# GpSimd's low-half passes: six moved to VectorE, 13 waits on named VectorE blocks, and a new order of steps

## The chip, the cores and the metric

One Trainium2 chip; the program runs on 8 of its cores at once, each on its own 512 tokens. The metric is the device time in microseconds of the slowest core. A core has five engines with instruction queues of their own, which run in order and wait for each other by semaphores: TensorE (matrix products), VectorE and ScalarE (elementwise work), GpSimd (elementwise work) and SyncE (here it starts the DMA transfers).

## The reference

The layer norm of the tokens feeds a state-space (SSM) block and a feed-forward block, and both are added to the tokens. `x` is (4, 1024, 256).

```python
xn = layernorm(x)                                   # over 256
out = x + ssm(xn) + ffn(xn)

def ssm(h):                                         # 32 heads of 64, 8 groups, state 32
    z, xBC, dt = split((h @ W_in + b_in) * mup)     # 2048, 2560, 32 columns
    xBC = silu(causal_conv(xBC, conv_w, 4 taps) + conv_b)
    x, B, C = split(xBC)                            # 2048, 8*32, 8*32
    dt = softplus(dt + dt_bias)
    state_t = exp(-dt_t * exp(A_log)) * state_(t-1) + dt_t * x_t (outer) B_t
    y = (state_t . C_t + D * x) * silu(z)
    y = y * rsqrt(mean(y*y in each of 8 groups) + eps) * norm_w
    return y @ W_out + b_out

def ffn(h):                                         # a shared expert of 704, 8 experts of 176, 2 chosen
    gate, up = h @ W_gate_up
    hidden = silu(gate) * up                        # weighted by the router's choice
    return hidden @ W_down
```

## The kernel before

Each core computes its 512 tokens (four chunks of 128) and, for the state that enters them, the same convolution inputs of the 512 tokens before. Each fp32 factor of a large product is split into two fp16 halves, high = fp16(w * s) and low = fp16(w * s - high), with a scale s taken from a Gram product; a product is then three matrix products (high x high, low x high, high x low: lines 606 to 608, helper `pairs`). The weights come in pieces: 4 of the x columns (`WX`), 4 of gate and up (`WGU`), 4 of down (`WDOWN`), 4 of z (`WZ`).

The low half of a piece is made in one of two ways. In the step "high" ScalarE makes the high half in one pass (L1023) and VectorE the low half in one pass with the scale inside (step "low", L1439, `scalar_tensor_tensor`). In the step "split" ScalarE first scales the raw piece in place (L1019), then copies it to fp16 (L1021), and GpSimd subtracts (step "split low", L1267, `tensor_tensor`). The raw gate and up pieces 1 and 2 lie in the memory of the down weights (`wd_h`, `wd_l`), the raw down weights in that of the x weights, and the convolution's silu later writes over these (`xbc`).

The middle of the program is one list, `MAIN`, of (step, number) pairs. Every engine walks through the whole list and issues its own part of each step, so the list sets the order on each queue, and semaphores set the rest. The steps that matter here:

- "feed" p and "own" p: TensorE projects two blocks of 128 columns of the tokens before, or of the own ones; ScalarE moves each out of PSUM twice (L1048, L1049) into the convolution's buffers. GpSimd keeps or puts in the 3 columns at their edges ("ends", L1293, and pads, L1304).
- "conv" p and "own conv" p: VectorE's three taps on two blocks, six instructions of 128x512 (`conv_taps`, L1539). Both operands are in SBUF. "silu" and "own silu" are ScalarE's.
- "experts" n: TensorE's gate and up products of 128 hidden columns and the row of router weights; "inner" n: VectorE's two operations on them (L1636, L1642), each with one operand in PSUM; "hidden high" n: ScalarE's fp16 copy; "hidden low" n: GpSimd's subtraction (L1310); "down" n: TensorE's down product, which waits for it. VectorE's inner n waits for the hidden low n - 2.
- "scale" j (after "gram", "norms", "spread"): the power of two by which piece set j is scaled; GpSimd takes one root in it ("largest").
- "take small", "route" and "dt": the router and the step sizes, some 45 small VectorE operations; "weigh b": 8 products out of PSUM (L1588); "states": TensorE's state of the tokens before.
- "take cum": VectorE's copy of the decay rows, with which the scan over the own tokens can start. The scan has 32 steps; the z products stand in it at the places of `Z_AT`.

The waits on low halves are on one counter for each set: an expert block that needs piece i waits for i + 1 passes.

Of the kernel before, what the change touches and what calls it, by code (L numbers as in the profile page):

```python
# [98 lines left out]
def place(k):  # L99
# [8 lines left out]
    ("scale", WGU), ("small", 0), ("take small", 0), ("largest", WGU), ("ends", 0), ("high", (WGU, 0)), ("exp", 0),
    ("feed", 1), ("feed", 2), ("low", (WGU, 0)), ("route", 0), ("gram", WDOWN), ("experts", 0), ("silu", 0),
    ("conv", 1), ("norms", WDOWN), ("inner", 0), ("ends", 1), ("conv", 2), ("split", (WGU, 1)), ("hidden high", 0),  # L110
    ("silu", 1), ("experts", 1), ("inner", 1), ("turn", 0), ("spread", WDOWN), ("split", (WGU, 2)),
    ("hidden high", 1), ("experts", 2), ("feed", 3), ("scale", WDOWN), ("hidden low", 0), ("ends", 2),
    ("largest", WDOWN), ("split low", (WGU, 1)), ("dt", 0), ("inner", 2), ("feed", 4), ("hidden high", 2),
    ("turn", 1), ("split", (WDOWN, 0)), ("split low", (WGU, 2)), ("hidden low", 1), ("hidden low", 2), ("ends", 3),
    ("split low", (WDOWN, 0)), ("conv", 3), ("tail", 0), ("take tail", 0), ("experts", 3), ("inner", 3),
    ("two banks", 0), ("tail decay", 0), ("split low", (WDOWN, 1)), ("hidden low", 3), ("ends", 4), ("hidden low", 4),
# [1794 lines left out]
```

## Time and profile before

| what | value |
| --- | --- |
| median of 3 runs | 356.93 us (356.77 to 357.65) |
| the profiled execution | 356.72 us, its span 354.8 us on the slowest core (347.9 to 354.8 over the eight) |
| busy time in the span | TensorE 301.3, VectorE 267.5, ScalarE 209.5, GpSimd 126.4 us |
| the chain that ended last | TensorE 41 %, VectorE 37 %, DMA 7 %, issue 6 %, ScalarE 5 % |

An engine counts as busy from the start to the end of each instruction, also while that instruction stands for something inside. Times in the rows below are from the start of the span.

### The profile page before, as it was taken

How to read it: one execution, taken by the hardware profiler on the slowest of the kernel's cores; microseconds unless marked ns; L12 is line 12 of the kernel's file. 1: busy time of each engine (PE TensorE's matmuls, PEld its weight loads, DVE VectorE, ACT ScalarE, POOL GpSimd, SP SyncE). 2: the span in 40 equal slices, each digit the busy share in tenths (PEclk: the TensorE clock that was granted, in tenths of full speed). 3: DMA queues.
4: the chain of work that ended last, by engine and by line, in shares of the span. 5: the costliest groups of instructions: out<-in, count | busy, mean ns of one | idle time of the engine just before them, and what ended most of it. 6: DMA issues, size and time to landing. Idle time of an engine off the chain costs nothing.

```text
span 354.8 us, 6296 instructions; the slowest of 8 cores (347.9 to 354.8 us)
## 1 busy us (share of the span) xinstructions
PE 301.3 (85%) x2423; PEld 196.0 (55%) x2423; DVE 267.5 (75%) x473; ACT 209.5 (59%) x381; POOL 126.4 (36%) x115
## 2 busy tenths in 40 slices
PE   0746996926989999997996889999797999999996
PEld 0614852515444555443442345999594878647785
DVE  2178299899897358999999954878999754785443
ACT  1276289824889996966784725547474366974000
POOL 2135502654521409564314315333543231333200
PEclk9966998975899999999999969999998999999999
DMA  7995330000000000010000027105510100000001
GB/s 182 329 333 165 106 147 0 0 1 2 0 0 3 2 0 3 3 59 0 2 0 1 0 61 267 49 14 118 181 32 0 31 25 9 2 0 1 0 2 59
DMA packets 8157, 19.41 MB, mean 55 GB/s; under 512 B 1024, under 2 KB 5728, under 8 KB 7232
## 3 DMA queue, kind: packets, MB, share of 16 engines
q1 hardware_dynamic: 8128, 19.01, 16.9%
q8 instruction: 19, 0.31, 0.4%
q14 instruction: 10, 0.08, 0.1%
HBM read 17.96 MB, written 1.05 MB: 54 GB/s over the span
## 4 chain that ended last, share of the span: by engine, by line
PE 41%; DVE 37%; DMA 7%; issue 6%; ACT 5%; SPq 2%; DVEq 0%; POOL 0%; ACTq 0%; POOLq 0%
DVE late L1539 12%; PE bank L990 8%; DMA xbc<-w_gu 7%; DVE arena L1539 6%; PE bank L606 4%; PE bank L608 4%; PE bank L607 4%; PE bank L850 4%; PE bank L839 3%; PE bank L656 2%; PE bank L811 2%; DVE arena L1636 2%; DVE gu_l L1796 2%; PE bank L793 1%; DVE xbc L1738 1%
## 5 line engine op out<-in xcount | busy, mean ns | idle before, releaser
L1539 DVE SCALAR_TENSOR_TENSOR arena<-arena,parm 128x512 f32<-128x512 f32 x45 | 36.3, 853 | 4.8 <-ACT arena L1049 3.8
L1539 DVE SCALAR_TENSOR_TENSOR late<-arena,parm,late 128x512 f32<-128x512 f32 x42 | 37.2, 932 | 1.9 <-ACT late L1049 1.9
L1189 ACT ACTIVATE late<-bank,da 128x128 f32<-128x128 f32 x64 | 17.6, 383 | 23.2 <-PE bank L802 23.2
L1048 ACT ACTIVATE arena<-bank,ev_bias,ev_scale 128x512 f32<-128x512 f32 x29 | 22.7, 781 | 12.9 <-PE bank L608 8.3
L606 PE MATMUL bank<-xh,gu_h 128*128 128x512 f16 (+1 forms) x68 | 28.4, 418 | 1.3 <-ACT arena L1049 0.7
L990 PE MATMUL bank<-gu_l,xbc 128*128 128x256 f32 x128 | 28.9, 386 | 0.0
L607 PE MATMUL bank<-xl,gu_h 128*128 128x512 f16 (+1 forms) x68 | 28.1, 413 | 0.0
L608 PE MATMUL bank<-xh,gu_l 128*128 128x512 f16 (+1 forms) x68 | 27.9, 410 | 0.0
L990 PEld LDWEIGHTS bank<-gu_l,xbc 128*128 128x128 f32 x128 | 24.6, 193 | 4.3 <-DVE wd_l L1769 0.8
L1738 DVE SCALAR_TENSOR_TENSOR xbc<-xbc,parm,bank 128x128 f32<-128x128 f32 x64 | 19.2, 341 | 9.9 <-PE bank L850 9.4
L1539 DVE SCALAR_TENSOR_TENSOR late<-late,parm 128x512 f32<-128x512 f32 x27 | 26.6, 986 | 0.0
L1769 DVE SCALAR_TENSOR_TENSOR wd_l<-bank,gv,wd_l 128x256 f32<-128x256 f32 x32 | 14.0, 479 | 14.3 <-PE bank L990 13.5
L1319 POOL TENSOR_TENSOR arena<-sc,cf 128x1024 f32<-128x1024 f32 x8 | 16.0, 2003 | 23.4 <-DVE sc L1716 15.5
L1310 POOL TENSOR_TENSOR arena<-arena 128x512 f16<-128x512 f32 (+1 forms) x9 | 12.7, 1410 | 32.4 <-ACT arena L1110 32.4
L839 PE MATMUL bank<-arena 128*128 128x128 f32 x128 | 19.1, 293 | 3.4 <-DVE arena L1647 2.4
L656 PE MATMUL bank<-xbc 128*128 128x128 bf16 (+1 forms) x110 | 10.6, 260 | 11.5 <-DMA xbc<-w_x 11.0
L1189 ACT ACTIVATE arena<-bank,da 128x128 f32<-128x128 f32 x64 | 17.9, 386 | 4.1 <-PE bank L802 4.1
L1636 DVE SCALAR_TENSOR_TENSOR arena<-bank,in_scale,arena 128x512 f32<-128x512 f32 (+1 forms) x17 | 12.6, 743 | 10.1 <-PE bank L608 6.2
L1310 POOL TENSOR_TENSOR late<-arena,late 128x512 f16<-128x512 f32 x8 | 11.5, 1437 | 22.6 <-ACT late L1110 22.6
L839 PEld LDWEIGHTS bank<-arena 128*128 128x128 f32 x128 | 16.7, 198 | 5.0 <-DVE arena L1647 2.9
L606 PE MATMUL bank<-late,wx_h 128*128 128x512 f16 (+1 forms) x40 | 14.8, 378 | 5.3 <-DVE wx_l L1439 4.9
L1360 POOL TENSOR_TENSOR arena<-arena 128x512 f32<-128x512 f32 x8 | 10.7, 1340 | 22.3 <-ACT arena L1177 19.9
(260 smaller groups left out, 839.3 us busy)
## 6 DMA issues: line engine op xcount, KB each, us to landing
xbc<-w_x SPq DMA_DIRECT2D x4, 640.0 KB, 10.7
xbc<-w_down SPq DMA_DIRECT2D x1, 2176.0 KB, 9.6
arena<-c_rows SPq DMA_DIRECT2D x32, 64.0 KB, 2.2
gu_h<-w_z SPq DMA_DIRECT2D x1, 2048.0 KB, 8.4
gu_l<-w_out SPq DMA_DIRECT2D x1, 2048.0 KB, 11.7
xbc<-w_gu SPq DMA_DIRECT2D x1, 1152.0 KB, 23.9
arena<-x SPq DMA_DIRECT2D x2, 512.0 KB, 8.5
xbc<-w_gu SPq DMA_DIRECT2D x1, 1024.0 KB, 15.1
```

Source lines behind the costliest of these rows:

```text
L606: mm(o, wh, rh, start=start, stop=False)
L607: mm(o, wh, rl, start=False, stop=False)
L608: return mm(o, wl, rh, start=False, stop=stop)
L656: last = mm(b[0:m, 0:m], w, w, start=i == 0 and k == 0, stop=i == PIECES[j] - 1 and k + P >= width, skip_group_check=True)
L839: mm(b[:, span(pr)], sbd[:, g, pr * P:(pr + 1) * P], crep[:, g, :], start=pr == 0, stop=False, skip_group_check=True)
L990: last = mm(b[:, j * D:(j + 1) * D], xbc[:, n, span(2 * k + j)], wo[:, n, :], start=n == 2 * g, stop=n == 2 * g + 1)
L1048: fn(u[n % RU][:, TAPS - 1:UW], b[:, :], ACT.Identity, bias=ev_bias[:, j:j + 1], scale=ev_scale[:, j:j + 1])
L1189: ins = fn(lb[s % 4][:, span(h)], b[:, span(h)], ACT.Exp, bias=da_own[:, q, 4 * g + h:4 * g + h + 1])
L1310: gp.tensor_tensor(hl[f % DOWN_LAG][0:m, :], hin[f % 2][0:m, :], hh[f % DOWN_LAG][0:m, :], ALU.subtract).then_inc(s_hl.sem, 1)
L1539: ins = v.scalar_tensor_tensor(a, uu[:, j:j + TT], w, a, ALU.mult, ALU.add)
L1636: v.scalar_tensor_tensor(h, b[0:m, :], in_scale[0:m, 0:1], gact[n % 2][0:m, :], ALU.mult, ALU.mult).then_inc(d_done.sem, 1)
L1738: ins = v.scalar_tensor_tensor(xx, xx, d_par[:, 2 * g + k:2 * g + k + 1], b[:, span(k)], ALU.mult, ALU.add)
```

## The change

Six low halves (x pieces 2 and 3, gate and up pieces 1 and 2, down pieces 2 and 3) go from "split" to "high" and "low": ScalarE's pass in place goes, and VectorE subtracts with the scale in one pass. GpSimd keeps gate and up piece 3 and down pieces 0 and 1. A new step, ("after", (what, p)), makes GpSimd's queue wait until VectorE has ended block p of "conv", "own conv" or "inner"; the new list has 13 of them. Every low half has a semaphore of its own, so that pieces may be done in any order. `MAIN` is a new list of the same other steps, and some places of the z work in the scan move.

```diff
-LOW_X_ON_DVE = 2
+LOW_X_ON_DVE = 4
-Z_GRAM_AT, Z_SCALE_AT, Z_SPLIT_AT = 5, 7, (8, 10, 11, 13)
+Z_GRAM_AT, Z_SCALE_AT, Z_SPLIT_AT = 5, 7, (8, 9, 11, 13)
-Z_AT = {18: 0, 19: 1, 20: 2, 22: 3, 23: 4, 25: 5, 26: 6, 29: 7}
+Z_AT = {18: 0, 19: 1, 21: 2, 22: 3, 26: 4, 27: 5, 28: 6, 29: 7}
 MAIN = [
-    ("tokens low", 1), ("feed", 0), ("conv", 0), ("tokens", 1), ("gram", WGU), ("norms", WGU), ("spread", WGU),
+    ("after", ("conv", 1)), ("ends", 0), ("feed", 0), ("conv", 0), ("feed", 1), ("tokens", 1), ("gram", WGU),
...
+    ("split low", (WDOWN, 1)), ("ends", 4), ("hidden low", 2), ("ends", 5), ("after", ("inner", 4)),
...
-        s_lo = {j: sem(f"s_lo{j}") for j in (WGU, WDOWN, WZ)}
+        s_low_of = {(j, i): sem(f"s_low{j}_{i}") for j in (WGU, WDOWN) for i in range(PIECES[j])}
+        s_lo_z = sem("s_lo_z")
...
-                    pe.wait_ge(s_lo[WGU], n // GU_BLOCKS + 1)
+                    pe.wait_ge(s_low_of[WGU, n // GU_BLOCKS], 1)
...
-                pe.wait_ge(s_lo[WDOWN], -(-(n + 1) * PIECES[WDOWN] // NF))
+                pe.wait_ge(s_low_of[WDOWN, -(-(n + 1) * PIECES[WDOWN] // NF) - 1], 1)
...
-                act.wait_ge(s_lo[WDOWN], PIECES[WDOWN])
+                act.wait_ge(s_low_of[WGU, PIECES[WGU] - 1], 1)
+                for i in range(PIECES[WDOWN]):
+                    act.wait_ge(s_low_of[WDOWN, i], 1)
...
-            for i in range(LOW_X_ON_DVE, CHUNKS - 1):
-                split_low(WX, i, s_lo_x[i])
...
+            def after(what, p):
+
+                if what == "conv":
+                    pool.wait_ge(s_pconv, min(2 * p + 2, NPREV))
+                if what == "own conv":
+                    pool.wait_ge(s_conv.sem, s_conv.at(2 * p + 1))
+                if what == "inner":
+                    pool.wait_ge(d_done.sem, d_done.at(("bc", p)))
+
             for what, p in MAIN:
+                if what == "after":
+                    after(*p)
                 if what == "tokens low":
                     tokens_low(p)
-                    split_low(WX, CHUNKS - 1, s_lo_x[CHUNKS - 1])
...
             split_low(WX, 0, s_lo_x[0])
             token_stats(1)
+            token_norm(1)
             for i in range(1, LOW_X_ON_DVE):
                 split_low(WX, i, s_lo_x[i])
-            token_norm(1)
```

The 13 named blocks, in the order of the list: conv 1, inner 4, inner 5, conv 4, conv 7, own conv 0, inner 8, inner 10, inner 11, own conv 8, own conv 5, own conv 7, inner 14. What follows each on VectorE's queue: the scale of gate and up, conv 5, conv 6, inner 4, conv 8, a low half, inner 9, own conv 3, own conv 4, the decay sums, inner 12, inner 13, own conv 9.

GpSimd's queue from the root for the down weights to the first down pieces, before (`gu_l` are low halves of gate and up, `wd_l` of down, lines 1310 hidden lows, 1293 ends, in brackets the semaphores waited for):

```order
L1262 TENSOR_TENSOR gmax<-gmax,half 128x1 [waits s_norm]
L1267 TENSOR_TENSOR gu_l<-wd_h,gu_h 128x2048 [waits s_hi1]
L1267 TENSOR_TENSOR gu_l<-wd_l,gu_h 128x2048 [waits s_hi1]
L1310 TENSOR_TENSOR arena<-arena 128x512 [waits s_hh]
L1310 TENSOR_TENSOR late<-arena,late 128x512 [waits s_hh]
L1293 COPY hist<-arena 128x3 [waits a_done]
L1293 COPY hist<-late 128x3 [waits a_done]
L1267 TENSOR_TENSOR wd_l<-xbc,wd_h 128x1088 [waits s_hi2] x2
```

and in the changed program (the lines move by 3 to 5: 1313 hidden lows, 1296 ends):

```order
L1267 TENSOR_TENSOR gmax<-gmax,half 128x1 [waits s_norm]
L1313 TENSOR_TENSOR arena<-arena 128x512 [waits s_hh]
L1296 COPY hist<-arena 128x3 [waits a_done]
L1296 COPY hist<-late 128x3 [waits a_done]
L1272 TENSOR_TENSOR wd_l<-xbc,wd_h 128x1088 [waits s_hi2] x2
L1296 COPY hist<-arena 128x3 [waits a_done] x2
L1313 TENSOR_TENSOR late<-arena,late 128x512 [waits s_hh]
```

The two passes of 128x2048 are gone from it. On VectorE's queue the same place, from the last steps of the down scale on, before (L1679 and on are "dt"):

```order
L1432 TENSOR_SCALAR up_s<-up_s 128x1
L1433 RECIPROCAL down_s<-up_s 128x1
L1602 TENSOR_SCALAR out_scale<-out_scale,down_s 128x1
L1679 TENSOR_SCALAR neg_a<-neg_a 128x32
L1515 TENSOR_SCALAR late<-late 128x256
L1516 RECIPROCAL late<-late 128x256
L1517 TENSOR_TENSOR late<-late 128x256
L1518 TENSOR_TENSOR late<-late 128x8x32
```

and in the changed program, where 1452 is the low half and 1649 and 1655 are inner 2:

```order
L1445 TENSOR_SCALAR up_s<-up_s 128x1
L1446 RECIPROCAL down_s<-up_s 128x1
L1615 TENSOR_SCALAR out_scale<-out_scale,down_s 128x1
L1452 SCALAR_TENSOR_TENSOR gu_l<-wd_l,up_s,gu_h 128x2048
L1452 SCALAR_TENSOR_TENSOR gu_l<-wd_h,up_s,gu_h 128x2048
L1649 SCALAR_TENSOR_TENSOR arena<-bank,in_scale,arena 128x512
L1655 TENSOR_TENSOR arena<-arena,bank 128x512
L1552 SCALAR_TENSOR_TENSOR late<-arena,parm,late 128x512
L1552 SCALAR_TENSOR_TENSOR late<-late,parm 128x512
```

The low halves of gate and up pieces 2 and 1 stand ahead of inner 2, and "dt" has moved ahead of conv 2. GpSimd's queue in the middle of the list, before (1304 are pads; `gu_l` is piece 3, the two `wd_l` down pieces 2 and 3):

```order
L1267 TENSOR_TENSOR wd_l<-xbc,wd_h 128x1088 [waits s_hi2]
L1293 COPY hist<-arena 128x3 [waits a_done] x2
L1310 TENSOR_TENSOR late<-arena,late 128x512 [waits s_hh]
L1304 TENSOR_TENSOR arena<-hist,parm 128x3 [waits a_done,s_hist,s_pconv]
L1304 TENSOR_TENSOR late<-hist,parm 128x3 [waits s_pconv]
L1304 TENSOR_TENSOR arena<-hist,parm 128x3 [waits s_pconv] x2
L1267 TENSOR_TENSOR gu_l<-xbc,gu_h 128x2304 [waits s_hi1]
L1267 TENSOR_TENSOR wd_l<-xbc,wd_h 128x1088 [waits s_hi2]
L1310 TENSOR_TENSOR late<-arena,late 128x512 [waits s_hh]
```

and in the changed program (1307 are pads; a wait for `s_pconv`, `s_conv` or `d_done` at an ends copy, a hidden low or a pad of another block is an "after"):

```order
L1296 COPY hist<-arena 128x3 [waits a_done] x2
L1296 COPY hist<-arena 128x3 [waits a_done,d_done]
L1296 COPY hist<-late 128x3 [waits a_done]
L1313 TENSOR_TENSOR arena<-arena 128x512 [waits s_hh]
L1313 TENSOR_TENSOR arena<-arena 128x512 [waits s_hh,s_pconv]
L1272 TENSOR_TENSOR gu_l<-xbc,gu_h 128x2304 [waits s_hi1]
L1296 COPY hist<-arena 128x3 [waits a_done,s_pconv]
L1296 COPY hist<-arena 128x3 [waits a_done]
L1307 TENSOR_TENSOR arena<-hist,parm 128x3 [waits a_done,s_hist,s_pconv]
L1307 TENSOR_TENSOR late<-hist,parm 128x3 [waits s_pconv]
L1313 TENSOR_TENSOR late<-arena,late 128x512 [waits s_hh]
L1307 TENSOR_TENSOR arena<-hist,parm 128x3 [waits s_pconv,s_conv]
```

The two down passes are gone, piece 3 of gate and up stands earlier, behind the hold on conv 4, and three other holds stand around it. On VectorE, down piece 2 in its new place between own conv 0 (1552) and the inners 8 and 9:

```order
L1552 SCALAR_TENSOR_TENSOR arena<-arena,parm 128x512
L1552 SCALAR_TENSOR_TENSOR late<-late,parm 128x512
L1452 SCALAR_TENSOR_TENSOR wd_l<-xbc,up_s,wd_h 128x1088
L1649 SCALAR_TENSOR_TENSOR arena<-bank,in_scale,arena 128x512
L1655 TENSOR_TENSOR arena<-arena,bank 128x512
L1649 SCALAR_TENSOR_TENSOR arena<-bank,in_scale,arena 128x512
L1655 TENSOR_TENSOR arena<-arena,bank 128x512
```

The low half stands ahead of four PSUM operations there, and own conv 1 follows them.

## Rows read from the trace of the kernel before

**Rows 1.** Two stretches: busy us (x instructions) of PE, PEld, DVE, ACT, POOL; PEclk, DMA.

```profile
39.00:99.00 60.00, 45.39 (x250) 25.61 (x254) 53.02 (x97) 40.57 (x50) 23.32 (x21) 0.83 0.11 38
99.00:205.00 106.00, 95.73 (x709) 47.00 (x700) 92.90 (x121) 82.90 (x131) 42.52 (x44) 1.00 0.02 6
```

**Rows 2.** Groups on VectorE in 99:205: count | busy us, mean ns | idle before.

```profile
L1539 DVE SCALAR_TENSOR_TENSOR arena<-arena,parm 128x512 f32<-128x512 f32 x36 | 30.0, 880 | 4.8 <-ACT arena L1049 3.8 <-ACT late L1049 1.0
L1539 DVE SCALAR_TENSOR_TENSOR late<-arena,parm,late 128x512 f32<-128x512 f32 x33 | 29.1, 929 | 1.9 <-ACT late L1049 1.9
L1539 DVE SCALAR_TENSOR_TENSOR late<-late,parm 128x512 f32<-128x512 f32 x21 | 20.2, 960 | 0.0
```

**Rows 3.** One line, the taps: duration ns min/median/max over the whole run.

```profile
L1539 DVE SCALAR_TENSOR_TENSOR arena<-arena,parm x45: 740/746/2903, 30.7 to 195.7; 128x512 f32<-128x512 f32 x45
```

**Rows 4.** Timeline of VectorE, 60 to 120: start us, us, line, operation [idle before].

```profile
67.41 3.22 DVE L1679 TENSOR_SCALAR neg_a<-neg_a 128x32 f32<-128x32 f32 x1
70.67 4.11 DVE L1515 TENSOR_SCALAR late<-late 128x256 f32<-128x256 f32 x1
...
82.30 0.29 DVE L1526 TENSOR_SCALAR da<-da 128x256 f32<-128x256 f32 x1
...
85.29 1.65 DVE L1539 SCALAR_TENSOR_TENSOR late<-arena,parm,late 128x512 f32<-128x512 f32 x1
...
88.18 2.73 DVE L1539 SCALAR_TENSOR_TENSOR late<-late,parm 128x512 f32<-128x512 f32 x1
...
93.87 4.88 DVE L1588 TENSOR_TENSOR arena<-bank,w_end 128x512 f32<-128x512 f32 x8
...
119.48 0.75 DVE L1636 SCALAR_TENSOR_TENSOR arena<-bank,in_scale,arena 128x512 f32<-128x512 f32 x1 [3.94 <-issue]
```

**Rows 5.** Timeline of GpSimd, 60 to 142.

```profile
66.52 4.07 POOL L1267 TENSOR_TENSOR gu_l<-wd_h,gu_h 128x2048 f16<-128x2048 f32 x1
70.55 4.07 POOL L1267 TENSOR_TENSOR gu_l<-wd_l,gu_h 128x2048 f16<-128x2048 f32 x1
...
94.34 2.25 POOL L1267 TENSOR_TENSOR wd_l<-xbc,wd_h 128x1088 f16<-128x1088 f32 x1 [3.98 <-ACT wd_h L1021]
96.56 1.16 POOL L1310 TENSOR_TENSOR late<-arena,late 128x512 f16<-128x512 f32 x1
...
119.23 2.26 POOL L1267 TENSOR_TENSOR wd_l<-xbc,wd_h 128x1088 f16<-128x1088 f32 x1
...
136.77 4.57 POOL L1267 TENSOR_TENSOR gu_l<-xbc,gu_h 128x2304 f16<-128x2304 f32 x1
```

**Rows 6.** VectorE's waits: us in total, times, longest; the first two from 39:99.

```profile
DVE late L1415 <- PE bank L656: 4.2, 1, 4.2
DVE lmax L1478 <- PE bank L643: 1.6, 1, 1.6
...
DVE arena L1539 <- ACT arena L1049: 3.8, 1, 3.8
```

**Rows 7.** The same (PE, PEld) for the first projection line, L606, alone.

```profile
99.00:205.00 106.00, 46.73 (x126) 12.25 (x126) 1.00 0.02 6
```

**Rows 8.** Timeline of TensorE at 140: start us, us, line, operation, count.

```profile
139.92 0.65 PE L707 MATMUL bank<-out_t,arena 128*32 128x64 f32 x32
140.50 1.09 PE L694 MATMUL bank<-cf,late 128*128 128x128 f32 x8
141.43 0.38 PE L606 MATMUL bank<-xh,wx_h 128*128 128x512 f16 x1
141.65 0.38 PE L607 MATMUL bank<-xl,wx_h 128*128 128x512 f16 x1
```

**Rows 9.** Groups on VectorE: the low halves made there, by shape.

```profile
L1439 DVE SCALAR_TENSOR_TENSOR wx_l<-xbc,up_s,wx_h 128x1280 f16<-128x1280 f32 x2 | 3.1, 1548 | 0.3 <-ACT wx_h L1023 0.3
...
L1439 DVE SCALAR_TENSOR_TENSOR gu_l<-xbc,up_s,gu_h 128x2048 f16<-128x2048 f32 x1 | 2.3, 2347 | 0.0
```

**Rows 10.** As rows 1, behind the decay rows; the clock is the 0.50.

```profile
204.40:211.20 6.80, 6.18 (x19) 3.36 (x20) 3.21 (x5) 1.83 (x3) 0.19 (x1) 0.50 0.31 80
```

More of the change, by code:

```diff
@@ L106 @@
 MAIN = [
-    ("tokens low", 1), ("feed", 0), ("conv", 0), ("tokens", 1), ("gram", WGU), ("norms", WGU), ("spread", WGU),
[L108 to L116, printed above, removed]
@@ L122 @@
-    ("ends", 7), ("split low", (WDOWN, 2)), ("ends", 8), ("hidden low", 6), ("experts", 7), ("split", (WGU, 3)),
-    ("inner", 7), ("conv", 7), ("down", 3), ("states", 4), ("down", 4), ("turn", 5), ("silu", 6), ("feed", 8),
-    ("turn", 6), ("states", 5), ("hidden high", 6), ("experts", 8), ("conv", 8), ("inner", 8), ("own", 0),
-    ("silu", 7), ("experts", 9), ("states", 6), ("own conv", 0), ("turn", 7), ("silu", 8), ("own conv", 1),
-    ("inner", 9), ("own", 1), ("split low", (WGU, 3)), ("hidden high", 7), ("states", 7), ("own silu", 0),
@@ L137 @@
-    ("hidden high", 14), ("experts", 15), ("inner", 15), ("own silu", 9), ("inner", 16), ("experts", 16),
-    ("hidden high", 15), ("hidden low", 15),
+    ("after", ("conv", 1)), ("ends", 0), ("feed", 0), ("conv", 0), ("feed", 1), ("tokens", 1), ("gram", WGU),
+    ("norms", WGU), ("spread", WGU), ("conv", 1), ("scale", WGU), ("small", 0), ("take small", 0), ("high", (WGU, 0)),
+    ("feed", 2), ("exp", 0), ("low", (WGU, 0)), ("gram", WDOWN), ("experts", 0), ("norms", WDOWN), ("route", 0),
+    ("inner", 0), ("dt", 0), ("conv", 2), ("largest", WGU), ("tokens low", 1), ("ends", 1), ("experts", 1),
@@ new lines @@
+    ("silu", 0), ("inner", 1), ("high", (WGU, 1)), ("hidden high", 0), ("silu", 1), ("high", (WGU, 2)),
+    ("spread", WDOWN), ("scale", WDOWN), ("turn", 0), ("feed", 3), ("hidden high", 1), ("experts", 2), ("feed", 4),
+    ("low", (WGU, 2)), ("low", (WGU, 1)), ("hidden low", 0), ("ends", 2), ("largest", WDOWN), ("hidden low", 1),
+    ("ends", 3), ("inner", 2), ("turn", 1), ("split", (WDOWN, 0)), ("conv", 3), ("tail", 0), ("take tail", 0),
+    ("two banks", 0), ("experts", 3), ("inner", 3), ("tail decay", 0), ("split low", (WDOWN, 0)),
@@ new lines @@
+    ("silu", 4), ("experts", 6), ("silu", 5), ("conv", 6), ("inner", 6), ("low", (WDOWN, 3)), ("states", 3),
+    ("turn", 4), ("ends", 6), ("after", ("inner", 5)), ("ends", 7), ("hidden low", 4), ("after", ("conv", 4)),
+    ("hidden low", 5), ("split low", (WGU, 3)), ("after", ("conv", 7)), ("ends", 8), ("conv", 7), ("split", (WGU, 3)),
+    ("down", 3), ("experts", 7), ("states", 4), ("silu", 6), ("feed", 8), ("down", 4), ("turn", 5), ("turn", 6),
+    ("hidden high", 6), ("states", 5), ("conv", 8), ("inner", 7), ("own", 0), ("silu", 7), ("hidden low", 6),
@@ L139 @@
+    ("experts", 16), ("inner", 16),
 ]
@@ L1330, in _ @@
                 if what == "split low":
[L1331 removed]
+                    split_low(*p, s_low_of[p])
                 if what == "ends":
@@ L1668, in _ @@
                 if what == "low":
-                    split_low(*p, s_lo[p[0]])
+                    split_low(*p, s_low_of[p])
                 if what == "scale":
```

50 lines of the change are left out of this document (26 added, 24 removed).

## The prediction

> **What bounds the kernel now.** I read first how busy each engine is in two stretches of the profiled execution (span 354.8 us): from VectorE's norms of the gate and up weights to the weighted B of the tokens before (39 to 99), and from there to VectorE's copy of the decay rows (99 to 205) [rows 1]. In the second stretch TensorE shows 95.7 of 106 us and VectorE 92.9; in the first VectorE shows 53.0 of 60. The reader is to see two engines that are nearly full and two that are not: ScalarE has 23 us free in the second stretch, GpSimd 63.
>
> Then I read what VectorE's full time is made of. A convolution tap reads two operands from SBUF and takes 0.746 us as a rule, but 2.9 at worst [rows 3], and the 90 taps of the second stretch have means of 0.88, 0.93 and 0.96 [rows 2]. Summed, 36 x 0.880 + 33 x 0.929 + 21 x 0.960 = 82.5 us, where 90 x 0.746 would be 67.1: 15.4 us of VectorE's 92.9 are not work. What they are shows in the two timelines side by side. A VectorE instruction on 32 elements a partition takes 3.22 us and ends with a GpSimd pass of 4.07; the next, 4.11 us, starts and ends with the following pass, where the same operation on the same shape later takes 0.29 [rows 4, 5]. A tap at 88.18, under a pass of the same kind over the first down piece, takes 2.73. But eight VectorE products that read PSUM take 4.88 us together, 0.61 each as they follow one another, although GpSimd's pass of 2.25 lies inside [rows 4, 5]. So a GpSimd pass stops VectorE's two-operand SBUF work for its whole length and leaves PSUM work alone, and a pass that falls on PSUM work or on a wait costs nothing (the one at 119.23 lies beside the expert's operation at 119.48, ahead of which VectorE had waited 3.9 us [rows 4, 5]).
>
> In the first stretch the stops add to 3.22 - 0.15 (estimate for so small an operation) + 4.11 - 0.29 + 2.73 - 0.75 + 2 x (1.65 - 0.75) = 10.7 us; the 1.65 is that of a tap under a hidden-low pass [rows 4], of which there were two.
>
> Last I read what VectorE waits for: 4.2 us at the very start of the first stretch for the Gram product, 1.6 for the small products, and in the second stretch, where it stands idle for 106 - 92.9 = 13.1 us, the 3.9 above and 3.8 for a feed [rows 6].
>
> **What TensorE needs.** In the second stretch the three projection lines ran 126 times each [rows 7], twelve of these with 3 columns, so 366 full products; one follows the other by 0.22 us [rows 8] (0.216 over long runs, my estimate): 79.1. Seven groups of 8 transposes at 0.93 (140.50 to 141.43), 256 small state products at 0.58 per 32 (139.92 to 140.50), and 11 selections at 0.22 add 6.5 + 4.6 + 2.4 [rows 8]. That is 92.6 us of 106, and the change takes none of it away. TensorE is therefore the floor of the second stretch, once VectorE stands less.
>
> **The change, part by part.**
> Low halves of the x weights: two passes leave GpSimd, VectorE gets two at 1.55 each [rows 9], 3.1 us around the first convolution. They are hidden: VectorE waits 4.2 us there for the Gram product [rows 6], which waits for its weights. Without that wait they would cost up to 3.1. The load of the down weights in SyncE's queue, which waits for the last of these halves, starts earlier; VectorE never waits for what comes of it, so it is worth nothing.
>
> Gate and up pieces 1 and 2: VectorE gets 2 x 2.35 = 4.7 [rows 9] and loses the 6.9 us of stops in the step-size work [rows 4].
>
> Down pieces 2 and 3: no row has 128x1088 on VectorE. By size it lies between the tap of 128x512 (0.75 [rows 3]) and the pass of 128x1280 (1.55 [rows 9]), nearer to the second; I take 1.3 each, 2.6 for two (1.5 to 3.1). Of GpSimd's two passes the one at 119.23 was free; the other stopped a tap, by 2.0 if as at 88.18 [rows 4, 5]: this trade is a loss of 0.6.
>
> Six in-place scalings leave ScalarE. It had 23 us idle in the second stretch and 19 in the first [rows 1], so I give nothing for them; were ScalarE the bound, they would be worth some 1 to 2 us each.
>
> Waits on named blocks: GpSimd's queue is held at 13 places. Behind each stand a hidden-low pass, history copies or pads, and for these wait TensorE's down products, ScalarE's feeds and VectorE's own next blocks. A pass of 1.16 us [rows 5] that starts as a convolution ends lies beside an expert's two PSUM operations, 1.4 us, and is free. But by the order only six of the 13 named blocks are followed on VectorE by PSUM work or small steps; seven (five of them experts) are followed by a convolution or by a low half, and there a pass is free only if VectorE waits just then. Price of a hidden-low pass: 0 to 0.9, as at 85.29. Of the twelve in the second stretch I let four hit, 3.6 us.
>
> The row at 85.29 is a tap that began when GpSimd's pass was already waiting for the tap before it. The Trainium skill, "SBUF — State Buffer", section "Who interferes with whom", says that issue order decides who of the two blocks, and that the first holds the shared port pair for its whole instruction. By that rule a pass released at the end of a block waits for VectorE's first tap and then stops the second, at all seven places: three more hits, 2.7 us, and 348.1 instead of the sum below; it leads to rival A.
>
> The pass over gate and up piece 3, 4.57 us [rows 5], longer than any PSUM run, I count at 4.2 (0 to 4.4). Together 8 us of stops stay, between 0 and some 18 (all twelve, piece 3 and both state spreads at some 1.6 by the lengths of their neighbours).
>
> Order. Convolution 1 now stands ahead of the scale of gate and up, whose chain (high half, low half, expert 0) starts 4.0 us later; in return the 1.6 us wait for the small products goes, since they are done meanwhile. GpSimd's two token passes now fall beside VectorE's small steps, up to 1.1 us of stops. In the scan four of TensorE's eight early gate products move later by one to three steps, and one high half of ScalarE's moves a step earlier, its low half on VectorE not: the same work, 0, within 1 either way.
>
> The four counters split into a semaphore for each piece; only ScalarE's first own silu waits for more, and for passes that lie long behind it: 0.
>
> **The sum.** First stretch: - 10.7 + 4.7 + stops that stay (two hidden lows 1.8, down piece 0 2.0, tokens 1.1: 4.9) - 1.6 for the wait = - 2.7; I use - 2.5, as the route may now wait a little for its exponentials (from - 7.5 without any stop to + 1). Second: VectorE needs 92.9 - 15.4 + 2.6 + 8 = 88 us, TensorE 92.6. Two engines this close wait for each other; the better filled one now runs 87 to 90 % full (92.6 of 106 by the floor). I take 95 % for TensorE, since no single engine leads any more: 97.5, so - 8.5 to - 9; I use - 9. Full, it would be - 13.4; at VectorE's present share (92.9 of 106) its 88 us make 100.4, - 5.6. Tail (205 on) and scan: 0. Total - 11.5: a span of 343.3, and by the 356.72 us of the profiled execution 345.2; that execution is 0.2 below the median of the runs, 356.93, so 345.4.
>
> **Rivals.**
> A. The waits miss: passes still fall on taps, since a wait only bounds the start from below. Then twelve hidden lows cost 10.8, piece 3 4.2, the spreads 3.3: VectorE needs 98.4, and at 95 % 103.6, - 2.4; with the first stretch - 5, 352. For it: seven holds end where two-operand work begins, and the rule named above. Against it: six end ahead of PSUM work or small steps, and VectorE's 13.1 idle us are there for the others. Chance 0.19.
> B. Both engines pack: second stretch at TensorE's floor, first stretch - 5: near 338.5. For it: VectorE's 13.1 idle us there are what a better order could fill. And on this core the clock granted was 0.50 from 204.4 to 211.2 [rows 10] (1.2 of 2.4 GHz); without that fall some 3 us more. Chance 0.10.
> C. Slower: held passes come late. VectorE's expert n waits for the low half n - 2, TensorE's down n for the low half n. If a hold makes a low half late by one convolution, 4.0 us (six taps at 0.66), three such places eat the gain, four make 361 and six 369. For it: GpSimd works in order, and a hold delays all that stands behind it, 13 times. Against it: GpSimd is free for 63 us of the 106, and the experts are spaced by several us. Chance 0.09.
> D. No change: gain and holds cancel. Chance 0.05.
>
> The forecast, 340 to 350, has 0.57. A measurement of this kernel can tell about 0.3 % (1.1 us). Faster: forecast, A and B, 0.86; same 0.05; slower 0.09. The range 339 to 354 leaves out C, D and half of B, 0.19 in all.
>
> **What would show it.** VectorE's busy time from the weighted B to the decay rows down from 92.9 to about 88, with the means of its taps near 0.80; the decay rows copied about 193 instead of 205; the two instructions of 3.22 and 4.11 back to tenths; TensorE over 90 us of that stretch's 97. The prediction is wrong if taps still last 1.6 and more by the dozen (A), or if VectorE's idle time in that stretch exceeds 15 us with GpSimd's low halves as what it waits for (C).

## The result, and the profile after

The changed kernel takes 341.36 us (median of 5 runs, 340.45 to 343.97) where the kernel before takes 356.93: a ratio of 0.9555 with a 95 % interval of 0.9524 to 0.9586, 15 to 17 us less. The forecast was 345.4 in a range of 339 to 354. In three of the five runs one die took over 1 % longer than the other at a lower granted clock, so the ratio is of the two others (341.13 and 341.36), and the times and ratios of the kernels further down are of such undisturbed runs alone.

The profiled execution took 341.13 us, its span 339.3 on the slowest core (334.1 to 339.3 over the eight). The slowest core differs from run to run, so I give the length of each part of the program twice: on the slowest core of the profiled execution, and as the median of its eight cores. The landmarks are those of the prediction: VectorE's norms of gate and up, the last product of the weighted B, the copy of the decay rows; the scan runs from VectorE's first operation of line 1705 (1718 after) to the end of its last of line 1727 (1740 after).

| part, us | before: slowest, median | after: slowest, median |
| --- | --- | --- |
| start, to the norms | 38.9, 37.0 | 35.7, 35.7 |
| first stretch, to the weighted B | 59.8, 59.7 | 54.1, 53.3 |
| second stretch, to the decay rows | 106.2, 106.2 | 100.4, 99.8 |
| start of the scan | 14.2, 11.4 | 11.4, 11.4 |
| scan | 86.5, 86.2 | 86.3, 86.3 |
| tail | 49.2, 48.6 | 51.5, 49.5 |
| span | 354.8 | 339.3 |

On the slowest core the parts give - 3.2 - 5.7 - 5.8 - 2.8 - 0.2 + 2.3 = - 15.4, and the spans differ by 15.5. The 2.8 and the 2.3 are those of single cores, as the medians show. In the second stretch the granted clock of TensorE was 0.95 to 0.96 on cores 0 to 3 after, and 1.00 on cores 4 to 7, where it took 99.0 to 99.1 us; before it was 0.97 to 1.00 on all eight, for 106.2 to 106.6. So at a clock of 1.00 the second stretch lost 7.1.

The two stretches of [rows 1] on the slowest core after, with the same columns:

```profile
36.00:90.00 54.00, 44.14 (x241) 23.52 (x245) 47.93 (x98) 31.80 (x41) 14.06 (x19) 0.84 0.04 14
90.00:190.00 100.00, 98.44 (x709) 48.26 (x697) 85.61 (x122) 82.38 (x132) 36.92 (x44) 0.96 0.02 6
```

TensorE has the same 709 instructions in the second stretch and is now busy for 98.4 of 100 us, at a granted clock of 0.96 (on core 7, at 1.00, for 94.8 of 99.1); VectorE's busy time fell from 92.9 to 85.6, although two low halves were added. The groups of VectorE there, which answer to [rows 2], with the new low halves of down below them:

```profile
L1552 DVE SCALAR_TENSOR_TENSOR arena<-arena,parm 128x512 f32<-128x512 f32 x36 | 28.5, 837 | 5.1 <-ACT arena L1053 4.3 <-ACT late L1053 0.8
L1552 DVE SCALAR_TENSOR_TENSOR late<-arena,parm,late 128x512 f32<-128x512 f32 x33 | 23.9, 773 | 1.0 <-ACT late L1053 1.0
L1552 DVE SCALAR_TENSOR_TENSOR late<-late,parm 128x512 f32<-128x512 f32 x21 | 16.6, 790 | 0.0
...
L1452 DVE SCALAR_TENSOR_TENSOR wd_l<-xbc,up_s,wd_h 128x1088 f16<-128x1088 f32 x2 | 2.7, 1348 | 0.0
```

The 90 taps sum to 36 x 0.837 + 33 x 0.773 + 21 x 0.790 = 72.2 us, 5.1 over the 67.1 that they need, where 15.4 were lost before. VectorE's timeline after (columns as in [rows 4]), at the places of the prediction:

```profile
42.08 0.19 DVE L1491 TENSOR_REDUCE lmax<-bank 128x4 f32<-128x32 f32 x1
...
42.93 0.75 DVE L1502 TENSOR_TENSOR late<-late,row 128x256 f32<-128x256 f32 x1
43.71 0.42 DVE L1503 TENSOR_TENSOR late<-late,row 128x256 f32<-128x256 f32 x1
...
54.19 0.17 DVE L1692 TENSOR_SCALAR neg_a<-neg_a 128x32 f32<-128x32 f32 x1
54.39 0.29 DVE L1528 TENSOR_SCALAR late<-late 128x256 f32<-128x256 f32 x1
...
60.52 1.27 DVE L1535 SCALAR_TENSOR_TENSOR late<-late 128x256 f32<-128x256 f32 x1
...
70.67 2.35 DVE L1452 SCALAR_TENSOR_TENSOR gu_l<-wd_l,up_s,gu_h 128x2048 f16<-128x2048 f32 x1
72.94 2.35 DVE L1452 SCALAR_TENSOR_TENSOR gu_l<-wd_h,up_s,gu_h 128x2048 f16<-128x2048 f32 x1
...
83.06 0.75 DVE L1649 SCALAR_TENSOR_TENSOR arena<-bank,in_scale,arena 128x512 f32<-128x512 f32 x1 [2.02 <-PE bank L612]
...
120.00 2.74 DVE L1552 SCALAR_TENSOR_TENSOR arena<-arena,parm 128x512 f32<-128x512 f32 x4 [4.28 <-ACT arena L1053]
...
148.99 4.57 DVE L1552 SCALAR_TENSOR_TENSOR arena<-arena,parm 128x512 f32<-128x512 f32 x4
```

and GpSimd's, as [rows 5]:

```profile
60.21 1.30 POOL L1313 TENSOR_TENSOR arena<-arena 128x512 f16<-128x512 f32 x1 [16.36 <-ACT arena L1116]
...
73.80 2.51 POOL L1313 TENSOR_TENSOR arena<-arena 128x512 f16<-128x512 f32 x1 [3.99 <-ACT arena L1116]
...
82.37 2.25 POOL L1272 TENSOR_TENSOR wd_l<-xbc,wd_h 128x1088 f16<-128x1088 f32 x1 [5.81 <-ACT wd_h L1025]
...
115.19 4.94 POOL L1272 TENSOR_TENSOR gu_l<-xbc,gu_h 128x2304 f16<-128x2304 f32 x1 [5.48 <-ACT gu_h L1025]
...
146.38 3.74 POOL L1322 TENSOR_TENSOR arena<-sc,cf 128x1024 f32<-128x1024 f32 x2
150.09 1.60 POOL L1313 TENSOR_TENSOR arena<-arena 128x512 f16<-128x512 f32 x1
```

The two instructions of 3.22 and 4.11 us are back to 0.17 and 0.29. The first down piece's pass (82.37) begins in VectorE's wait ahead of 83.06 and ends beside PSUM work, and the pass over gate and up piece 3 (115.19 to 120.13) in its wait of 4.28 ahead of 120.00: both free. A hidden-low pass at 73.80 lies beside a low half of VectorE's, which keeps its 2.35; it is the pass that takes 2.51 instead of 1.16. What is left in the first stretch is 0.3 at 42.93, under a token pass, and 0.85 at 60.52, under the hidden low at 60.21 (42.93's like takes 0.42 right behind it). In the second it is most plainly seen at 148.99: four taps in 4.57 us instead of 2.7, stopped by a state pass and by the pass at 150.09.

The small products are no longer waited for (42.08 has no idle time ahead of it). VectorE's waits in the first stretch, us in total, times, longest:

```profile
DVE arena L1649 <- PE bank L612: 2.0, 1, 2.0
DVE up_s L1444 <- POOL gmax L1267: 1.3, 2, 0.7
```

The chain that ended last, by engine, was TensorE 41 % and VectorE 37 % before, and is now:

```profile
PE 69%; DVE 15%; DMA 7%; issue 3%; ACT 3%; SPq 2%; POOL 1%; DVEq 0%; ACTq 0%; POOLq 0%
```

That is core 1, whose TensorE ran at the lower clock in the second stretch (0.96 above). On core 7, at 1.00 there, the shift is smaller:

```profile
PE 58%; DVE 24%; DMA 7%; issue 4%; ACT 2%; SPq 2%; DVEq 0%; POOL 0%; ACTq 0%
```

### The profile page after: what moved, and what is told of

It is laid out like the page before. It is cut to its first block, busy times and chain, and to the rows that moved or that the text cites. A ratio compares the mean times of both kernels' runs of the same rounds, so it can differ in the third digit from the quotient of the medians.

```text
span 339.3 us, 6306 instructions; the slowest of 8 cores (334.1 to 339.3 us)
## 1 busy us (share of the span) xinstructions
PE 302.3 (89%) x2423; PEld 194.0 (57%) x2423; DVE 255.7 (75%) x479; ACT 200.7 (59%) x375; POOL 102.8 (30%) x109
## 4 chain that ended last, share of the span: by engine, by line
PE 69%; DVE 15%; DMA 7%; issue 3%; ACT 3%; SPq 2%; POOL 1%; DVEq 0%; ACTq 0%; POOLq 0%
PE bank L610 11%; PE bank L611 10%; PE bank L612 10%; PE bank L994 9%; DMA xbc<-w_gu 7%; PE bank L854 4%; PE bank L843 4%; PE bank L660 3%; DVE late L1552 2%; PE bank L698 2%; PE bank L815 2%; PE bank L797 2%; DVE gu_l L1809 2%; PE bank L805 2%; PE bank L806 2%
## 5 line engine op out<-in xcount | busy, mean ns | idle before, releaser
L1552 DVE SCALAR_TENSOR_TENSOR arena<-arena,parm 128x512 f32<-128x512 f32 x45 | 34.8, 819 | 5.1 <-ACT arena L1053 4.3
L610 PE MATMUL bank<-xh,gu_h 128*128 128x512 f16 (+1 forms) x68 | 27.5, 405 | 5.1 <-DVE arena L1649 5.0
L1552 DVE SCALAR_TENSOR_TENSOR late<-arena,parm,late 128x512 f32<-128x512 f32 x42 | 30.2, 767 | 1.0 <-ACT late L1053 1.0
L994 PE MATMUL bank<-gu_l,xbc 128*128 128x256 f32 x128 | 30.8, 404 | 0.0
L994 PEld LDWEIGHTS bank<-gu_l,xbc 128*128 128x128 f32 x128 | 25.8, 203 | 4.9 <-issue 0.8
L1782 DVE SCALAR_TENSOR_TENSOR wd_l<-bank,gv,wd_l 128x256 f32<-128x256 f32 x32 | 14.0, 480 | 16.2 <-PE bank L994 15.4
L610 PE MATMUL bank<-late,wx_h 128*128 128x512 f16 (+1 forms) x40 | 16.6, 423 | 5.6 <-DVE wx_l L1452 4.9
L1322 POOL TENSOR_TENSOR arena<-sc,cf 128x1024 f32<-128x1024 f32 x8 | 15.1, 1893 | 20.3 <-DVE sc L1729 15.6
L1552 DVE SCALAR_TENSOR_TENSOR late<-late,parm 128x512 f32<-128x512 f32 x27 | 21.1, 780 | 0.0
L1053 ACT ACTIVATE late<-bank,late 128x512 f32<-128x512 f32 x23 | 18.2, 790 | 0.0
L1137 ACT ACTIVATE arena<-bank,down_s 128x512 f32<-128x512 f32 (+1 forms) x17 | 11.8, 692 | 9.0 <-PE bank L612 8.9
```

Of the source, the lines that this page charges most:

```text
L610: mm(o, wh, rh, start=start, stop=False)
L994: last = mm(b[:, j * D:(j + 1) * D], xbc[:, n, span(2 * k + j)], wo[:, n, :], start=n == 2 * g, stop=n == 2 * g + 1)
L1053: ins = fn(acc[n % RACC], b[:, :], ACT.Identity, bias=tap_bias[:, k:k + 1], scale=tap_scale[:, k:k + 1])
L1322: gp.tensor_tensor(sbd[:, 4 * b:4 * b + 4, :].rearrange("p g (h w) -> p g h w", h=4), sc[:, 4 * b:4 * b + 4, :].unsqueeze(2).broadcast_to( ...
L1552: ins = v.scalar_tensor_tensor(a, uu[:, j:j + TT], w, a, ALU.mult, ALU.add)
```

## The experiments

My theory after the result: the gain is VectorE's stops going away, down to a floor that TensorE sets in the second stretch. What it left open is which part of the change takes the stops away (the trade of six low halves, the 13 holds, or the new list), and whether TensorE is the floor. Twelve kernels, each timed in 3 rounds beside the kernel before, which took 355.5 to 355.8 us there (medians); the ratio is to these. "First" and "second" are the two stretches, medians of eight cores:

| kernel | time, us | ratio to before, 95 % | first | second |
| --- | --- | --- | --- | --- |
| before | 356.93 | 1 | 59.7 | 106.2 |
| changed | 341.36 | 0.9555 (0.9524 to 0.9586) | 53.3 | 99.8 |
| trade_only | 360.55 | 1.0130 (1.0073 to 1.0188) | 56.5 | 114.2 |
| trade_moved | 349.95 | 0.9852 (0.9797 to 0.9907) | 56.7 | 104.5 |
| order_only | 350.66 | 0.9862 (0.9797 to 0.9928) | 61.0 | 102.0 |
| no_trade | 351.88 | 0.9888 (0.9835 to 0.9941) | 61.0 | 101.5 |
| no_holds | 340.71 | 0.9564 (0.9501 to 0.9628) | 54.0 | 99.7 |
| x_back | 342.88 | 0.9643 (0.9610 to 0.9675) | 54.0 | 99.1 |
| gu_back | 347.65 | 0.9793 (0.9753 to 0.9832) | 60.4 | 99.2 |
| down_back | 343.03 | 0.9642 (0.9612 to 0.9672) | 53.8 | 101.2 |
| z_old | 342.00 | 0.9616 (0.9567 to 0.9666) | 53.8 | 99.2 |
| pe_light | 340.11 | 0.9558 (0.9517 to 0.9598) | 53.5 | 98.7 |
| dve_light | 338.65 | 0.9548 (0.9488 to 0.9609) | 53.5 | 97.7 |
| both_light | 334.76 | 0.9412 (0.9375 to 0.9449) | 53.5 | 93.7 |

The 99.8 of the changed kernel holds the lower clock of its cores 0 to 3. The granted clock of the second stretch was 0.98 to 1.00 in the kernels below it that keep the new list, so their last column is to be read against 99.0 to 99.1.

**The trade alone: trade_only and trade_moved.** The list of before, with the six low halves given to VectorE in the places they had; no holds, z work as before.

```diff
-("split", (WGU, 1)) ... ("split low", (WGU, 1))
+("high", (WGU, 1)) ... ("low", (WGU, 1))
...
-("split low", (WDOWN, 3))
+("low", (WDOWN, 3))
```

> The old list of steps, no holds; only the six low halves go to VectorE in one pass. Theory P (VectorE's stops under GpSimd's passes are what the time came from): the first stretch (norms to weighted B) loses stops of 6.9 and gets 4.7 of work, so about 57.5 instead of 59.8; the second stretch (to the decay rows) gets 2.6 and loses 2.0, so 106 as before; 354 to 355 us. Theory O (the new order did it): 357, no change.

It is slower than before. The first stretch gained its 3.2 us; the second lost 8. ScalarE's longest wait there (us in total, times, longest):

```profile
ACT xbc L1106 <- DVE wd_l L1449: 7.6, 1, 7.6
```

VectorE's wait in the same stretch:

```profile
DVE sc L1619 <- PE bank L708: 7.9, 1, 7.9
```

And in VectorE's timeline the low half that ScalarE waits for:

```profile
150.19 1.35 DVE L1449 SCALAR_TENSOR_TENSOR wd_l<-xbc,up_s,wd_h 128x1088 f16<-128x1088 f32 x1
```

ScalarE's first own silu writes over the raw down weights, so it waits for all low halves of down. As a pass of GpSimd's the last of them was done early; on VectorE's queue it stands behind everything that VectorE does before 150. To test that, one step was moved up in the same list:

```diff
-("conv", 8), ("inner", 8), ("own", 0),
+("conv", 8), ("low", (WDOWN, 3)), ("inner", 8), ("own", 0),
...
-("down", 5), ("low", (WDOWN, 3)), ("state", 0),
+("down", 5), ("state", 0),
```

> trade_only with one step moved: down piece 3's low half, which VectorE made at 150 us there, now stands ahead of inner 8, before the own tokens' first block. Nothing else differs. If the loss of trade_only (361.5) came from ScalarE's first own silu, which waits for that low half, and from VectorE's state that waits in turn for TensorE's states behind it, both waits (7.5 and 7.9 us) go, the second stretch falls from 114 back to 104 to 106, and the time is 351 to 354: the gain of the first stretch, -3, stays, and VectorE stopped less in the second is worth little in the old order. Rival: the old order can't take two more passes on VectorE wherever they stand, since VectorE is its bound; then the second stretch stays over 110 and the time over 358.

The second stretch fell from 114.2 to 104.5 and the time from 360.6 to 350.0, a little under the 351 to 354 expected. So the loss was one step's place, and the trade without the new list is worth about 1.5 %.

**The list and the holds: no_holds, no_trade, order_only.** Each takes one part out of the changed kernel, or both.

```diff
-("after", ("conv", 1)),
...
-("after", ("inner", 14)),
```

> The changed kernel without its 13 holds: the same list, the same six low halves on VectorE. Theory P: hidden-low passes fall on taps again, some eight more stops of 0.9; the second stretch gets 3 to 5 us longer, 344 to 347 us. Theory O: GpSimd's passes cost nothing that TensorE would not have waited for anyway: 341 to 342, as with the holds.

> The changed kernel with its list and its 13 holds, but the six low halves back on GpSimd, with ScalarE's extra pass. Theory P: two passes of 4.1 and two of 2.25 stop VectorE where it has two-operand work, less the 7.3 us of low halves that VectorE no longer makes: 343 to 346 us. Theory O: 341 to 342.

> The new list alone: no holds, the six low halves on GpSimd. Theory P: most of the stops of before are back (over 20 us in the tap and step-size work); 349 to 353 us. Theory O: nearly the whole gain stays, 342 to 345 us.

Without the 13 holds the time is the same (0.9564 against 0.9555), and VectorE's taps are stopped in the second stretch by 5.5 us against 5.1. At a clock of 1.00 that stretch takes 99.6 to 99.9 instead of 99.0 to 99.1: the holds may be worth 0.5 to 0.9 there, not the 3 to 5 of theory P. Without the trade, the new list gains 1.1 % with the holds (351.9 us, where both theories had 341 to 346) and 1.4 % without them. Neither of the two theories held alone: the trade is worth 1.5 % in the old list, the list 1.4 % without the trade, and both together 4.4 %.

A part of that difference belongs to how the kernels without the trade were made. The list of before had one x pass beside the four token norms and the other behind the token passes, at 36.83 us; no_trade and order_only have both beside the norms. Their start is 38.9 and 39.4 us long (medians) against 37.0 before, some 2 us or 0.6 %, which the new list by itself need not cost.

**Why trade and list need each other: x_back, gu_back, down_back.** Each gives one pair of low halves back to GpSimd in the changed kernel (x_back puts both x passes beside the token norms, as no_trade does; its expectation says "as before", which holds for one of them). The edit of gu_back:

```diff
-("high", (WGU, 1)) ... ("low", (WGU, 1))
+("split", (WGU, 1)) ... ("split low", (WGU, 1))
```

> The changed kernel with gate and up pieces 1 and 2 back on GpSimd. Two passes of 4.1 us stand in GpSimd's queue ahead of the root for the down weights, for which VectorE waited 8.8 us when none of the trade was made: theory, the first stretch goes from 53 to 58 to 61, the time to 346 to 349. Rival by the prediction's terms (4.7 of work against 6.9 of stops): 343 to 344.

The first stretch goes back to 60.4. GpSimd's timeline in it:

```profile
69.98 4.51 POOL L1272 TENSOR_TENSOR gu_l<-wd_l,gu_h 128x2048 f16<-128x2048 f32 x1 [21.77 <-ACT gu_h L1025]
74.45 4.05 POOL L1272 TENSOR_TENSOR gu_l<-wd_h,gu_h 128x2048 f16<-128x2048 f32 x1
78.46 1.15 POOL L1313 TENSOR_TENSOR arena<-arena 128x512 f16<-128x512 f32 x1
79.56 0.31 POOL L1296 COPY hist<-arena 128x3 f32<-128x3 f32 x2
79.83 0.55 POOL L1267 TENSOR_TENSOR gmax<-gmax,half 128x1 f32<-128x1 f32 x1
```

In VectorE's timeline the instruction that waits for the last row:

```profile
80.41 0.15 DVE L1444 TENSOR_SCALAR up_s<-gmax 128x1 uint32<-128x1 uint32 x1 [8.00 <-POOL gmax L1267]
```

In the new list the two passes stand ahead of the root for the down weights, a pass of 0.55 us for which VectorE waits 8.0. In the list of before the root stood ahead of them, and they cost stops instead. So this run prices a place in GpSimd's queue, not only the passes.

> The changed kernel with x pieces 2 and 3 back on GpSimd, and their place in the start-up as before. My theory from the run without any of the trade: the two token norms are stopped 2.3 us each again, the norms of gate and up begin 2 to 4 us later, everything behind is unmoved: 343 to 346. Rival, as the prediction had it: worth nothing, since VectorE waits there for the Gram product: 340.5 to 342.5.

The start grows from 35.7 to 39.0 (median); the time, 342.9, lies at the lower edge of the theory. VectorE's four token norms in its timeline, of x_back first:

```profile
28.69 5.96 DVE L1486 TENSOR_SCALAR arena<-arena,mv,rstd 128x256 f32<-128x256 f32 x4 [0.92 <-POOL rstd L1277]
```

The same of the kernel before:

```profile
27.09 3.66 DVE L1471 TENSOR_SCALAR arena<-arena,mv,rstd 128x256 f32<-128x256 f32 x4 [0.92 <-POOL rstd L1272]
```

And of the changed kernel:

```profile
25.01 1.38 DVE L1484 TENSOR_SCALAR arena<-arena,mv,rstd 128x256 f32<-128x256 f32 x4 [1.14 <-POOL rstd L1277]
```

One x pass of 2.6 us fell on them before, and two do so here. TensorE's products of the tokens wait 1.9 to 2.7 us for the norms in x_back, and its Gram product of gate and up begins right behind them, at 33.6 to 36.5 us; in the changed kernel it begins at 31.3 to 33.6, on most cores after a wait for its weights.

> The changed kernel with down pieces 2 and 3 back on GpSimd. VectorE has 2.6 us less to do in the second stretch and is stopped by up to 2.0 for each pass. The prediction called this part of the trade a loss of 0.6, so its going back a gain: 340 to 341.5. Rival: in the new list both passes fall on taps, and GpSimd's later passes are held up: second stretch +1 to +2.5, 342.5 to 344.

The second stretch grows by 1.4 (median), and by 1.7 to 2.6 against the cores of the changed kernel whose clock was 1.00; the prediction had the opposite sign. A down pass in GpSimd's timeline:

```profile
107.93 2.79 POOL L1272 TENSOR_TENSOR wd_l<-xbc,wd_h 128x1088 f16<-128x1088 f32 x1 [8.35 <-ACT wd_h L1025]
```

The four taps of VectorE's that it falls on:

```profile
106.54 4.74 DVE L1552 SCALAR_TENSOR_TENSOR late<-arena,parm,late 128x512 f32<-128x512 f32 x4
```

And VectorE's waits for GpSimd in the second stretch:

```profile
DVE arena L1649 <- POOL late L1313: 2.5, 1, 2.5
DVE arena L1649 <- POOL arena L1313: 1.7, 1, 1.7
```

The pass stops a tap by 2.0 us, against 2.7 of low halves that VectorE is spared. VectorE is as busy as on core 7 of the changed kernel (86.5 of 101.6 us, 86.6 of 99.1 there). What makes the stretch longer is idle time, 2.5 us more, and a count of stops doesn't show it: 1.2 of it stand at the two waits shown, 4.2 for hidden lows behind the passes in the queue, where core 7 of the changed kernel waited 3.0 for ScalarE. The rest was not followed to one wait.

**Is TensorE the floor? pe_light, dve_light, both_light.** Two kernels lighten one engine by nearly the same amount, the third both. pe_light leaves out the third of the own tokens' three products, dve_light one of the three taps of own convolutions 0 to 5.

```diff
-project(b[:, :], x_columns(wx_h, k), x_columns(wx_l, k), i)
+project(b[:, :], x_columns(wx_h, k), x_columns(wx_l, k), i, light=item[0] == "u")
```

> The changed kernel with less TensorE work: the own tokens' projections leave out the third of their three products (low weights by high tokens), 40 products of 0.22 us, 8.7 us, all in the second stretch. If TensorE is what fills that stretch now (98 busy of 100, some 92 of it needed), the stretch falls by 6 to 9 and the time to 332 to 335. If VectorE's chain still sets it, it falls by less than 2 (339 to 341). If the two wait for each other, 3 to 5 (336 to 338).

```diff
-conv_taps([...], s_conv.sem)
+conv_taps([...], s_conv.sem, (0, 2) if p < 6 else (0, 1, 2))
```

> The changed kernel with less VectorE work by about the same amount: the own convolutions 0 to 5 leave out one of their three taps, 12 instructions of 0.746 us, 9.0 us, all in the second stretch. TensorE as the floor: the stretch falls by less than 2, time 339 to 341.5. VectorE as the bound: -6 to -9, 332 to 335. Both, waiting for each other: -3 to -5.

> The two lighter kernels in one: the own projections leave out a third product (8.7 us of TensorE) and own convolutions 0 to 5 a tap (9.0 us of VectorE). Each alone took 1 to 2 us from the second stretch. Theory now: two bounds of nearly the same length stand there, the taken one being the other's when one is lightened. Then both together take 5 to 9 us: second stretch 91 to 95, time 331 to 336. Rival: a third engine or a chain (ScalarE shows 82 to 85 busy of 100 there) holds the stretch; then the two together take about what they take singly, 1 to 4, and the time is 338 to 340.

The second stretch fell by 1.1, by 2.1, and with both by 6.1 (medians, from 99.8). From the 99.0 to 99.1 of the cores whose clock was 1.00 it is 0.4, 1.4 and 5.4 (pe_light itself at 0.98): with both, far more than the two singly. Busy times in it, columns as in [rows 1], of pe_light on its slowest core:

```profile
93.90:192.70 98.80, 89.38 (x669) 43.13 (x669) 87.41 (x123) 82.40 (x133) 37.40 (x44) 0.98 0.02 6
```

The same of dve_light:

```profile
89.70:187.40 97.70, 94.82 (x709) 47.31 (x709) 77.18 (x111) 82.51 (x132) 35.52 (x44) 1.00 0.02 7
```

And of both_light:

```profile
91.40:184.60 93.20, 88.27 (x670) 43.66 (x670) 76.18 (x111) 81.50 (x131) 36.35 (x43) 0.98 0.02 7
```

Where TensorE has 40 instructions less it is busy for 89 of 98.8, and the stretch stays nearly as long; where VectorE has 12 less it falls to 77, with little more to show for it. The chain that ended last moves only in part: 50 % on TensorE and 29 % on VectorE over the span of pe_light, 59 and 25 in dve_light, 58 and 24 on core 7 of the changed kernel. Two limits within some 1.5 us of each other fit the three times, and TensorE as the only floor does not. That these limits are two separate chains is argued from the times, not shown. Even with both lightened only 5 to 6 of some 9 us come out; what holds the rest (ScalarE shows 81.5 of 93.2) wasn't tried.

**The scan: z_old.**

```diff
-Z_SPLIT_AT = (8, 9, 11, 13)
+Z_SPLIT_AT = (8, 10, 11, 13)
-Z_AT = {18: 0, 19: 1, 21: 2, 22: 3, 26: 4, 27: 5, 28: 6, 29: 7}
+Z_AT = {18: 0, 19: 1, 20: 2, 22: 3, 23: 4, 25: 5, 26: 6, 29: 7}
```

> The changed kernel with the z work of the scan in its old places (the gate products at steps 18, 19, 20, 22, 23, 25, 26, 29, the second high half a step later). My theory: the same work in other free places, the scan (86 us) and the time the same within 1 us, 340.5 to 342.5. Rival: the places were part of the gain; then the scan grows by 1 to 3 and the time is 342.5 to 344.5.

The scan took 85.5 us (median of its cores) against 86.3, so the places are no part of the gain that this profile shows. The ratio, 0.9616, is 0.6 % above that of the changed kernel with intervals that overlap; no part of the program shows that difference, and I leave it open.

No kernel that does the whole work beats the changed kernel by more than its interval; no_holds equals it with 13 steps less.

## Why the prediction came out as it did

**That it gets faster, and by what: right in the main.** The stops were what VectorE lost: 15.4 us became 5.1 in the second stretch and 10.7 became 1.2 in the first, and most of the passes that stay lie in VectorE's waits, beside its PSUM work, or beside a low half. The time lies 4 us below the forecast, inside the range, by errors in both directions: on the slowest core the start, the first stretch and the start of the scan came out 3.2, 3.2 and 2.8 better than the sum had them, the second stretch and the tail 3.2 and 2.3 worse. That they cancel so far is luck.

**First stretch: - 2.5 forecast, - 5.7 measured (- 6.4 median).** The term that was mis-sized is "stops that stay (two hidden lows 1.8, down piece 0 2.0, tokens 1.1: 4.9)": they measured 1.2. With that, - 10.7 + 4.7 + 1.2 - 1.6 = - 6.4 is what came in the median. That it fits so closely is in part luck: on the slowest core VectorE's busy time fell by 5.1 and its idle time by 0.9, so the wait was worth less than the 1.6. trade_only shows who took them away: in the old list 0.9 + 0.9 + 2.0 of them were still there, and its first stretch is 3.2 us shorter than before, not 6.4. The forecast for the trade by itself was 4.7 - 6.9 = - 2.2; the larger part of the error is the list, for which the sum had only the wait of 1.6 less 1.1 for the tokens.

**x low halves and start: 0 forecast.** In the old list the price was nearly right: the start is 38.1 in trade_only and 37.6 in trade_moved, 37.0 before (medians). The stop of 2.3 us on the token norms, which the prediction didn't look at, cost the kernel before little or nothing: behind it TensorE's Gram product of gate and up still waited 0.2 to 0.3 us for its weights on four of the eight cores, and over the eight it began at 30.9 to 33.1 us, against 31.3 to 33.6 after. What the start gained is that product's own time. Of the same 66 instructions on the slowest core, before:

```profile
33.05:38.91 5.86, 5.82 (x66) 5.65 (x66) 1.68 (x3) 1.83 (x4) 4.87 (x3) 0.65 0.02 5
```

and after:

```profile
31.67:35.67 4.00, 3.96 (x66) 3.78 (x66) 3.08 (x6) 1.33 (x3) 0.00 (x0) 1.00 0.97 352
```

Before, TensorE stood for 3.2 us waiting for the token norms, and the granted clock was 0.50 (1.2 of 2.4 GHz) from 30.3 to 37.1 us, into that product. In the changed list the products of feed 1 fill that place. The medians of the product's time are 5.5 and 4.0, and in trade_only, which has no stop there but the old list and a wait of 2.7 to 4.6 us for the weights, 5.5. So this gain goes with the list, for which the sum has no such term; it is read from these traces, and no run changes that place alone. In the new list two passes on the norms do cost: the start is 39.0 in x_back, and 35.7 in the changed kernel (36.2 to 37.4 in the seven others that keep the list and the trade of x).

**Second stretch: - 9 forecast, - 5.8 measured (- 6.4 median, - 7.1 at a clock of 1.00).** VectorE's need came out lower than the 88 us of the forecast, 85.6: four hidden lows hit, as forecast, for 0.9 each, and a fifth for 0.6, a state pass for 0.9, and gate and up piece 3 for 0 where 4.2 was counted. The two low halves of down measured 1.35 each (1.3 taken). The step that failed is the fill: "I take 95 % for TensorE, since no single engine leads any more". Its 92.6 us fill 94 % of the 99.0 of cores 4 to 7 and 92 % of the 100.4 to 101.2 of cores 0 to 3, since VectorE's limit is nearly the same as TensorE's, as the three lighter kernels suggest. So "TensorE is therefore the floor of the second stretch" holds for one of two limits only. The lower clock of cores 0 to 3 adds the last 1.3 to 2.2. The decay rows are copied at 189.5; 193 was forecast, with a stretch of 97.

**Trade of down pieces: a loss of 0.6 forecast.** down_back makes it a gain of 1.4 to 2.6: I priced stops and work (2.0 and 2.7 measured), and not the idle time that follows from the passes' place in the queue.

**The holds.** I took them as the reason why eight of the twelve hidden lows would be free. They are not: no_holds stops VectorE nearly as much and takes as long. So that five hits came where four were counted is luck as far as the holds go. Rival A (the waits miss) and rival C (held passes come late) both rested on them, and neither happened. The pass at 150.09 starts while the first of the four taps from 148.99 runs, takes 1.60 instead of 1.16, and the second of these taps takes 1.64 instead of 0.75. There the trace agrees with the rule that rival A named (the Trainium skill, "SBUF — State Buffer", section "Who interferes with whom": issue order decides who blocks). But by that mechanism all seven places would have been hit, for 348.1 us; the list put the passes beside waits and PSUM work instead, and the measured time decides.

**Tail and scan: 0 forecast.** The scan is the same. On the slowest core the start of the scan is 2.8 shorter, because the low clock of [rows 10], which three cores of that execution had (14.1 to 14.2 for that part, 11.4 on the other five), isn't there; the tail is 2.0 to 3.1 longer on cores 0 to 3 of this execution, where the granted clock was lower again (0.92 over the tail on core 1), and 0.3 shorter on the others.

## What to carry over

Price moved work by three things: what it does on its new engine, whom it stopped on the old one, and who waits for what stands behind it in either queue; in these runs the third decided (8 us in trade_only, 7 in gu_back) and it is invisible in busy times. A list of steps and a change of engine are not two gains to be added: here they brought 1.4 to 1.5 % each alone and 4.4 % together, though some 0.6 % of the difference is the longer start of the kernels without the trade. Where two engines were at 94 % and at 87 % of a stretch, taking 9 us of work from one of them brought 0.4 and 1.4, from both 5.4.
